# Pairwise dot products on one Trainium2 core: stores moved from SyncE's queue to ScalarE's, products written column by column, the last group packed apart

## The chip, the cores and the metric

The kernel runs on one core of one Trainium2 chip. The metric is the device time of one execution in microseconds (us). TensorE (PE), VectorE (DVE), ScalarE (ACT), GpSimd (POOL) and SyncE (SP) each run their own stream of instructions and meet through semaphores. A DMA is issued by an engine's sequencer and moved by 16 DMA engines that all queues of the core share.

## What is computed

```python
# x: (2048, 64, 128) float32
iu, ju = np.triu_indices(64, k=1)
gram = jnp.einsum('bfd,bgd->bfg', x, x)   # 64 x 64 dot products for each of 2048 batches
return gram[:, iu, ju]                    # (2048, 2016) float32
```

For each of 2048 batches all 64 feature vectors of length 128 are multiplied with each other, and the 2016 products above the diagonal are kept, row after row. 67.1 MB are read and 16.5 MB are written.

## The kernel before

**Units.** A unit is 16 batches, one load of 512 KB. There are 128 units. TensorE, ScalarE and VectorE handle them in order.

- SyncE loads unit k into `x_sb`, a ring of 8 slots (`XS`, L151). Slot k % 8 is free when TensorE has transposed unit k - 8 (semaphore `transposed`, L150).
- TensorE transposes a unit in 16 pieces of 64 x 64 from `x_sb` into the PSUM tile `xt_ps` (L177). A unit fills two of its four slots (`TS`), so two units fit. Before it starts unit k it waits, at L172, until ScalarE has moved both halves of unit k - 2 (semaphore `moved`).
- ScalarE copies each half from `xt_ps` to `xt_sb` (`move_half`, L216), two copies of 128x512 a unit.
- TensorE multiplies each batch's 128x64 tile with itself into `gram_ps` (L190). It works in pairs of units: transposes of units k and k + 1, then products of units k - 2 and k - 1, for which both units must have been moved (L184). Each product is recorded as two matmuls, 32 records a unit. `gram_ps` has four slots of one unit (`GS`); in one slot a partition holds 8 batches x 64 products, and a product's 64 columns are written side by side.
- VectorE copies a unit's products from `gram_ps` to `gram_sb` (`evict_unit`, L243), then, after four units, transposes the group in blocks of 32 x 32 into `square` (L252). Its input there is read with b innermost, a step of 64 elements from one element to the next.

**Groups and stores.** Four units make a group (32 groups), two groups make a store (8 units, 16 stores). `square`, `upper` and `lower` have two slots (`QS`) that alternate from store to store. GpSimd packs the triangle of a store out of `square` into the rows `upper` and `lower` with 31 copies (`pack`, L122), each over both groups of the store. It packs stores 0 to 14; before store n it waits for the two groups (`swapped`, L135) and for the landing of store n - 2 (`stored`, L137). `upper` of one batch is 1520 elements, `lower` is 496.

A store is four DMAs (`store_half`, L105): `upper` for the partition halves h = 0 and 1, then `lower` for h = 0 and 1. In the kernel before they go out from SyncE's queue, in the stream of the loads: after the load of unit 8s + 7 of a turn of 16 units SyncE waits until the store of the same s in the turn before is packed (L143), issues its four DMAs, and goes on with the next load.

**The end.** The last store (15) is not packed by GpSimd. After each of its two groups VectorE packs `upper` (`pack_upper`, L259) and ScalarE packs `lower` (L231) of that group, each copy over one group only. VectorE does this between the transposes of the two groups. SyncE issues store 14, then for each group `lower` and `upper`.

Of the kernel before, what the change touches and what calls it, by code (L numbers as in the profile page):

```python
def build(nc, x, out):
# [4 lines left out]
    fp32 = mybir.dt.float32  # L6
    ALU = mybir.AluOpType
    P = 128
    BLK = 32
    B, F, D = x.shape  # L10
# [11 lines left out]
    PAIRS = UB // 2  # L22
    GU = BLK // PAIRS
    GROUPS = UNITS // GU
    SG = 2
    SU = SG * GU
    STORES = GROUPS // SG

    XS, TS, XTS, GS, QS = 8, 4, 4, 4, 2
# [21 lines left out]
    NP = len(BOTH)  # L51


    STORE_AT = 7

    x_units = x.rearrange("(u b) (g t) d -> u (b g) (t d)", b=UB, t=FPP)
    out_stores = out.rearrange("(s g b h) n -> s h b g n", g=SG, b=BLK, h=2)
# [1 line left out]
    with ExitStack() as ctx:  # L59
        def sb(name, shape):  # L60
            return ctx.enter_context(nc.sbuf_tensor(name, shape, fp32))

        def sem(name):
            return ctx.enter_context(nc.semaphore(name))

        x_sb = sb("x_sb", [P, XS, FPP * D])
        xt_sb = sb("xt_sb", [P, XTS, UB * F])
        gram_sb = sb("gram_sb", [P, 2, BLK, F])
        square = sb("square", [P, QS, SG, SQ])
        upper = sb("upper", [P, QS, SG, N0])  # L70
        lower = sb("lower", [P, QS, SG, N1])
        ident = sb("ident", [P, P])
        xt_ps = ctx.enter_context(nc.psum_tensor("xt_ps", [P, TS, FPP, HP], fp32))
        gram_ps = ctx.enter_context(nc.psum_tensor("gram_ps", [P, GS, PAIRS, F], fp32))

        ident_zeroed = sem("ident_zeroed")
        ident_ready = sem("ident_ready")
# [6 lines left out]
        evicted = sem("evicted")  # L84
        swapped = sem("swapped")
        packed = sem("packed")
        packed_up = [sem(f"packed_up{a}") for a in range(SG)]
        packed_low = [sem(f"packed_low{a}") for a in range(SG)]
        stored = [sem(f"stored{s}") for s in range(QS)]

        block = ctx.enter_context(nc.Block())
# [1 line left out]
        def known(turn):  # L93
            return isinstance(turn, int)
# [30 lines left out]
        def _(pool):  # L125
# [6 lines left out]
            for n in range(STORES - 1):  # L132
# [4 lines left out]
                    pool.wait_ge(stored[s], turn * 64)  # L137
                pack(pool, nc.gpsimd.tensor_copy, packed, n * NP if n else None, s, 0, SG, BOTH, 2)

        @block.sync  # L140
        def _(sp):
            def store(turn, s):
                sp.wait_ge(packed, (turn * QS + s + 1) * NP)  # L143
                for half in range(2):
                    store_half(sp, turn, s, 0, SG, half)

            def body(turn):
                for k in range(BODY):
                    if not (known(turn) and k < XS):
                        sp.wait_ge(transposed, 2 * (turn * BODY + k - XS + 1))  # L150
                    sp.dma_start(x_sb[:, k % XS, :], x_units[turn * BODY + k]).then_inc(loaded[k % XS], 16)  # L151
                    if k % SU == STORE_AT and not (known(turn) and turn == 0):
                        store(turn - 1, k // SU)

            turns(sp, body)

            t, s = TURNS - 1, QS - 1
            store(t, s - 1)
            for a in range(SG):
                sp.wait_ge(packed_low[a], len(LOWER))  # L160
                store_half(sp, t, s, a, a + 1, 1)
                sp.wait_ge(packed_up[a], len(UPPER))
                store_half(sp, t, s, a, a + 1, 0)
            for s in range(QS):
                sp.wait_ge(stored[s], 64 * (TURNS + (s == QS - 1) * (SG - 1)))

        @block.tensor
        def _(pe):
            def transpose_unit(turn, k):
                pe.wait_ge(loaded[k % XS], 16 * (turn * (PBODY // XS) + k // XS + 1))  # L170
                if not (known(turn) and turn * 2 * PBODY + 2 * k < TS):
                    pe.wait_ge(moved, turn * 2 * PBODY + 2 * k + 2 - TS)  # L172
                pe.sem_inc(begun, 1)
                for t in range(FPP):
                    for half in range(2):
                        p0 = half * HP
                        last = nc.tensor.transpose(xt_ps[:, (2 * k + half) % TS, t, :],  # L177
                                                   x_sb[p0:p0 + HP, k % XS, t * D:(t + 1) * D],
                                                   ident[p0:p0 + HP, p0:p0 + HP])
                        if t == FPP - 1:  # L180
                            last.then_inc(transposed, 1)

            def gram_unit(turn, k):
                pe.wait_ge(moved, 2 * (turn * PBODY + k + 1))  # L184
                if not (known(turn) and turn * PBODY + k < GS):
                    pe.wait_ge(evicted, turn * PBODY + k - GS + 1)
                for m in range(PAIRS):
                    for h in range(2):
                        xb = xt_sb[:, k % XTS, (2 * m + h) * F:(2 * m + h + 1) * F]
                        last = nc.tensor.matmul(gram_ps[h * F:(h + 1) * F, k % GS, m, :], xb, xb,  # L190
                                                start=True, stop=True)
                last.then_inc(grams, 1)

            def body(turn):
                for k0 in range(0, PBODY, STEP):
                    for k in range(k0, k0 + STEP):
                        transpose_unit(turn, k)
                    if not (known(turn) and turn * PBODY + k0 < STEP):
                        for k in range(k0 - STEP, k0):
                            gram_unit(turn, k)  # L200

            pe.wait_ge(ident_ready, 1)
            body(0)
            with pe.Fori(1, PTURNS) as turn:
                body(turn)
            for k in range(PBODY - STEP, PBODY):
                gram_unit(PTURNS - 1, k)

        @block.scalar
        def _(act):  # L210
            def move_half(turn, k, half):
                act.wait_ge(transposed, 2 * (turn * BODY + k) + half + 1)
                if half == 0 and not (known(turn) and turn * BODY + k < XTS):
                    act.wait_ge(grams, turn * BODY + k - XTS + 1)
                dst = xt_sb[:, k % XTS, half * HP * FPP:(half + 1) * HP * FPP].rearrange("d (c t) -> d c t", t=FPP)
                nc.scalar.copy(dst, xt_ps[:, (2 * k + half) % TS, :, :].rearrange("d t c -> d c t")).then_inc(moved, 1)  # L216

            def body(turn):
                for k in range(BODY):
                    for half in range(2):  # L220
                        move_half(turn, k, half)

            turns(act, body)


            t, s = TURNS - 1, QS - 1
            act.wait_ge(padded, 1)
            act.wait_ge(stored[s], t * 64)
            for a in range(SG):
                act.wait_ge(swapped, GROUPS - SG + a + 1)  # L230
                pack(act, nc.scalar.copy, packed_low[a], None, s, a, a + 1, LOWER, 1)  # L231

        @block.vector
        def _(dve):
            nc.vector.memset(square[:, :, :, HF * F:SQ], 0.0).then_inc(padded, 1)  # L235

            def evict_unit(turn, k):
                dve.wait_ge(grams, turn * BODY + k + 1)
                g = k // GU
                if k % GU == 0 and not (known(turn) and turn * BG + g < 2):  # L240
                    dve.wait_ge(swapped, turn * BG + g - 1)
                m = k % GU * PAIRS
                nc.vector.tensor_copy(gram_sb[:, g % 2, m:m + PAIRS, :], gram_ps[:, k % GS, :, :]).then_inc(evicted, 1)  # L243

            def swap_group(turn, g):
                for u in range(GU):
                    evict_unit(turn, g * GU + u)
                dve.wait_ge(evicted, (turn * BG + g + 1) * GU)
                s, a = g // SG, g % SG
                if a == 0 and not (known(turn) and turn == 0):  # L250
                    dve.wait_ge(packed, (turn * QS + s - QS + 1) * NP)
                nc.vector.transpose(square[:, s, a, 0:HF * F].rearrange("p (j i) -> p j i", j=F),  # L252
                                    gram_sb[:, g % 2, :, :].rearrange("p b j -> p j b")).then_inc(swapped, 1)

            def body(turn):
                for g in range(BG):
                    swap_group(turn, g)

            def pack_upper(a):  # L259
                dve.wait_ge(padded, 1)  # L260
                dve.wait_ge(swapped, GROUPS - SG + a + 1)
                dve.wait_ge(stored[QS - 1], (TURNS - 1) * 64)  # L262
                pack(dve, nc.vector.tensor_copy, packed_up[a], None, QS - 1, a, a + 1, UPPER, 1)

            body(0)
            with dve.Fori(1, TURNS - 1) as turn:
                body(turn)
            for g in range(BG):
                swap_group(TURNS - 1, g)
                if g >= BG - SG:  # L270
                    pack_upper(g - (BG - SG))


_IN = "r_x"
# [17 lines left out]
```

## Time and profile before

| | us |
|---|---|
| median of 3 runs | 273.17 (273.15 to 275.33) |
| the profiled execution, its own time | 270.61 |
| span of that execution, first to last instruction | 268.8 |

| engine | busy us | share of the span |
|---|---|---|
| TensorE, matmul | 218.2 | 81% |
| VectorE | 213.8 | 80% |
| GpSimd | 172.8 | 64% |
| ScalarE | 142.1 | 53% |
| DMA engines (mean of 16) | - | 86% |

Times in the rows below are from one profiled execution, in us from the start of its span, unless marked ns. Names are `out<-in` with the kernel's tiles; SPq is SyncE's sequencer, which issues DMAs. TensorE's granted clock (PEclk) is 1.00 at 2.4 GHz and 0.50 at 1.2 GHz; over the whole span it averages 0.933. Issuing a DMA is not counted as busy time of an engine.

### The profile page before, as it was taken

The numbers are of one execution on the slowest core, as the hardware profiler recorded it, in microseconds if no ns is written. First come the engines' busy times: TensorE is split into PE (matmuls) and PEld (weight loads), VectorE is DVE, ScalarE is ACT, GpSimd is POOL, SyncE is SP. The second block draws the span as 40 slices with busy tenths as digits, with TensorE's granted clock in tenths as the row PEclk, the third lists the DMA queues.
The fourth block names the chain that finished last, engine by engine and source line by source line (L and its number), as shares of the span: only waits on it lengthen the run. The fifth ranks groups of instructions, "written<-read, shape, count | busy, mean of one in ns | idle before, by whom it ended". The sixth has DMA issues, their size and how long they took to land.

```text
span 268.8 us, 15059 instructions
## 1 busy us (share of the span) xinstructions
PE 218.2 (81%) x6144; PEld 206.8 (77%) x6144; DVE 213.8 (80%) x195; ACT 142.1 (53%) x289; POOL 172.8 (64%) x501
## 2 busy tenths in 40 slices
PE   3896799798978999599978999598979999699000
PEld 2886799698978999599968999597968989698000
DVE  0275799779894999669993999699894999589993
ACT  3554466545553656436643666455645656455423
POOL 1000595929797497928897497939596596919700
PEclk9999999889997999989997999999997999899855
DMA  7998846999999998899899998999989998990162
GB/s 272 418 408 313 310 163 161 331 406 313 376 261 410 338 382 275 318 416 367 331 249 390 391 412 241 324 420 339 396 265 404 333 397 256 354 407 13 40 191 77
DMA packets 23629, 83.79 MB, mean 312 GB/s; under 512 B 3136, under 2 KB 5184, under 8 KB 23616
## 3 DMA queue, kind: packets, MB, share of 16 engines
q1 hardware_dynamic: 23616, 83.64, 86.4%
q8 instruction: 6, 0.10, 0.1%
q14 instruction: 7, 0.06, 0.1%
HBM read 67.11 MB, written 16.52 MB: 311 GB/s over the span
## 4 chain that ended last, share of the span: by engine, by line
POOL 26%; PE 24%; DVE 19%; DMA 15%; SPq 9%; issue 5%; ACT 0%; DVEq 0%; POOLq 0%
POOL upper L122 17%; PE gram_ps L190 16%; DMA x_sb<-x 15%; DVE square L252 12%; POOL lower L122 8%; SPq L105 8%; PE xt_ps L177 8%; DVE upper L122 4%; DVE gram_sb L243 4%; SPq L151 2%; ACT xt_sb L216 0%; SPq L150 0%; DVEq L262 0%; POOLq L135 0%
## 5 line engine op out<-in xcount | busy, mean ns | idle before, releaser
L216 ACT COPY xt_sb<-xt_ps 128x512 f32<-128x512 f32 x256 | 132.7, 598 | 111.0 <-PE xt_ps L177 110.7
L122 POOL COPY upper<-square 128x252 f32<-128x252 f32 (+16 forms) x255 | 133.6, 524 | 79.9 <-DVE square L252 79.9
L190 PE MATMUL gram_ps<-xt_sb 128*64 128x64 f32 x4096 | 142.1, 231 | 1.7 <-issue 1.7
L190 PEld LDWEIGHTS gram_ps<-xt_sb 128*64 128x64 f32 x4096 | 133.1, 145 | 6.5 <-issue 2.0
L252 DVE STREAM_TRANSPOSE square<-gram_sb 128x2048 f32<-128x2048 f32 x32 | 124.7, 3897 | 2.4 <-POOL upper L122 0.2
L243 DVE COPY gram_sb<-gram_ps 128x512 f32<-128x512 f32 x128 | 81.7, 679 | 46.7 <-PE gram_ps L190 46.7
L177 PE MATMUL xt_ps<-ident,x_sb 64*128 64x64 f32 x2048 | 83.9, 231 | 28.2 <-DMA x_sb<-x 23.4
L177 PEld LDWEIGHTS xt_ps<-ident,x_sb 64*128 64x128 f32 x2048 | 73.7, 143 | 34.7 <-issue 31.0
L122 POOL COPY lower<-square 128x124 f32<-128x124 f32 (+3 forms) x240 | 75.8, 316 | 0.0
L122 ACT COPY lower<-square 128x62 f32<-128x62 f32 (+15 forms) x32 | 8.0, 251 | 10.8 <-DVE square L252 9.8
L122 DVE COPY upper<-square 128x126 f32<-128x126 f32 (+16 forms) x34 | 9.8, 288 | 1.3
L216 ACT ACT_TABLE_LOAD x1 | 1.3, 1283 | 0.7 <-PEq L285 0.7
L235 DVE MEMSET square<- 128x128 f32 x1 | 0.2, 165 | 0.8 <-PEq L285 0.8
L128 POOL TENSOR_SCALAR_AFFINE_SELECT ident<-ident 128x128 f32<-128x128 f32 x1 | 0.3, 293 | 0.2 <-POOL ident L126 0.2
L126 POOL MEMSET ident<- 128x128 f32 x1 | 0.2, 205 | 0.3 <-POOLq L285 0.3
L285 POOL MEMSET const-float32-0.0<- 128x1 f32 x1 | 0.1, 100 | 0.2 <-issue 0.2
L285 POOL MEMSET const-bfloat16-1.0<- 128x1 bf16 x1 | 0.1, 103 | 0.0
L285 POOL MEMSET const-uint8-127<- 128x1 uint8 x1 | 0.1, 103 | 0.0
L285 POOL MEMSET const-float32-1.0<- 128x1 f32 x1 | 0.1, 100 | 0.0
## 6 DMA issues: line engine op xcount, KB each, us to landing
x_sb<-x SPq DMA_DIRECT2D x128, 512.0 KB, 7.1
out<-upper SPq DMA_DIRECT2D x30, 380.0 KB, 4.4
out<-lower SPq DMA_DIRECT2D x30, 124.0 KB, 4.2
out<-upper SPq DMA_DIRECT2D x4, 190.0 KB, 2.4
out<-lower SPq DMA_DIRECT2D x4, 62.0 KB, 1.8
```

Of the source, the lines that this page charges most:

```text
L105: eng.dma_start(out_stores[turn * QS + s, h, :, g0:g1, cols], rows[q0:q0 + BLK, s, g0:g1, :]).then_inc(stored[s], 16)
L122: copy(dst, src).then_inc(done, 1)
L126: nc.gpsimd.memset(ident[:, :], 0.0).then_inc(ident_zeroed, 1)
L128: nc.gpsimd.affine_select(out=ident[:, :], in_=ident[:, :], compare_op=ALU.not_equal, fill=1.0, base=0, pattern=[[-1, P]], channel_multipl ...
L151: sp.dma_start(x_sb[:, k % XS, :], x_units[turn * BODY + k]).then_inc(loaded[k % XS], 16)
L177: last = nc.tensor.transpose(xt_ps[:, (2 * k + half) % TS, t, :], x_sb[p0:p0 + HP, k % XS, t * D:(t + 1) * D], ident[p0:p0 + HP, p0:p0 + HP])
L190: last = nc.tensor.matmul(gram_ps[h * F:(h + 1) * F, k % GS, m, :], xb, xb, start=True, stop=True)
L216: nc.scalar.copy(dst, xt_ps[:, (2 * k + half) % TS, :, :].rearrange("d t c -> d c t")).then_inc(moved, 1)
L235: nc.vector.memset(square[:, :, :, HF * F:SQ], 0.0).then_inc(padded, 1)
L243: nc.vector.tensor_copy(gram_sb[:, g % 2, m:m + PAIRS, :], gram_ps[:, k % GS, :, :]).then_inc(evicted, 1)
L252: nc.vector.transpose(square[:, s, a, 0:HF * F].rearrange("p (j i) -> p j i", j=F), gram_sb[:, g % 2, :, :].rearrange("p b j -> p j b")).t ...
L285: nc = bacc.Bacc("TRN2", target_bir_lowering=False, num_devices=1)
```

## The change

The diff has four parts.

1. SyncE's loop only loads. The four DMAs of a store go out from ScalarE's stream, in its loop after `move_half` of unit 8s + 6 of a turn, again with the store of the same s of the turn before. ScalarE waits there for `packed`. Stores 0 to 13 go this way; stores 14 and 15 stay on SyncE after its loop.
2. `gram_ps` and `gram_sb` are laid out with the batch innermost. A product's 64 columns are written to PSUM with a step of 8 elements (32 bytes). The eviction reads one run of 512 and writes 64 runs of 8 elements, 32 elements apart. The transpose of a group reads one run of 2048 elements; its output is as before.
3. The last store: its first group is packed by GpSimd (31 copies over one group) after store 14, its second group by ScalarE (`lower`) and VectorE (`upper`) after the last transpose. VectorE no longer packs between the last two groups.
4. SyncE's end: store 14, then the first group's four DMAs when GpSimd has packed it, then `lower` and `upper` of the second group.

```diff
-    STORE_AT = 7
+    STORE_AT = SU - 2
...
-        gram_sb = sb("gram_sb", [P, 2, BLK, F])
+        gram_sb = sb("gram_sb", [P, 2, F, BLK])
...
-        gram_ps = ctx.enter_context(nc.psum_tensor("gram_ps", [P, GS, PAIRS, F], fp32))
+        gram_ps = ctx.enter_context(nc.psum_tensor("gram_ps", [P, GS, F, PAIRS], fp32))
...
+            pool.wait_ge(swapped, GROUPS - 1)
+            pool.wait_ge(stored[QS - 1], (TURNS - 1) * 64)
+            pack(pool, nc.gpsimd.tensor_copy, packed, (STORES - 1) * NP, QS - 1, 0, SG - 1, BOTH, 2)
+
         @block.sync
         def _(sp):
-            def store(turn, s):
-                sp.wait_ge(packed, (turn * QS + s + 1) * NP)
-                for half in range(2):
-                    store_half(sp, turn, s, 0, SG, half)
-
             def body(turn):
                 for k in range(BODY):
...
                     sp.dma_start(x_sb[:, k % XS, :], x_units[turn * BODY + k]).then_inc(loaded[k % XS], 16)
-                    if k % SU == STORE_AT and not (known(turn) and turn == 0):
-                        store(turn - 1, k // SU)
...
             t, s = TURNS - 1, QS - 1
-            store(t, s - 1)
-            for a in range(SG):
-                sp.wait_ge(packed_low[a], len(LOWER))
-                store_half(sp, t, s, a, a + 1, 1)
-                sp.wait_ge(packed_up[a], len(UPPER))
-                store_half(sp, t, s, a, a + 1, 0)
+            sp.wait_ge(packed, (STORES - 1) * NP)
+            for half in range(2):
+                store_half(sp, t, s - 1, 0, SG, half)
+            sp.wait_ge(packed, STORES * NP)
+            for half in range(2):
+                store_half(sp, t, s, 0, SG - 1, half)
+            sp.wait_ge(packed_low, len(LOWER))
+            store_half(sp, t, s, SG - 1, SG, 1)
+            sp.wait_ge(packed_up, len(UPPER))
+            store_half(sp, t, s, SG - 1, SG, 0)
...
-                        last = nc.tensor.matmul(gram_ps[h * F:(h + 1) * F, k % GS, m, :], xb, xb,
+                        last = nc.tensor.matmul(gram_ps[h * F:(h + 1) * F, k % GS, :, m], xb, xb,
...
+            def store(turn, s):
+                act.wait_ge(packed, (turn * QS + s + 1) * NP)
+                for half in range(2):
+                    store_half(act, turn, s, 0, SG, half)
+
             def body(turn):
                 for k in range(BODY):
                     for half in range(2):
                         move_half(turn, k, half)
+                    if k % SU == STORE_AT and not (known(turn) and turn == 0):
+                        store(turn - 1, k // SU)
...
-            act.wait_ge(stored[s], t * 64)
-            for a in range(SG):
-                act.wait_ge(swapped, GROUPS - SG + a + 1)
-                pack(act, nc.scalar.copy, packed_low[a], None, s, a, a + 1, LOWER, 1)
+            act.wait_ge(swapped, GROUPS)
+            act.wait_ge(stored[QS - 1], (TURNS - 1) * 64)
+            pack(act, nc.scalar.copy, packed_low, None, QS - 1, SG - 1, SG, LOWER, 1)
...
-                nc.vector.tensor_copy(gram_sb[:, g % 2, m:m + PAIRS, :], gram_ps[:, k % GS, :, :]).then_inc(evicted, 1)
+                nc.vector.tensor_copy(gram_sb[:, g % 2, :, m:m + PAIRS], gram_ps[:, k % GS, :, :]).then_inc(evicted, 1)
...
                 nc.vector.transpose(square[:, s, a, 0:HF * F].rearrange("p (j i) -> p j i", j=F),
-                                    gram_sb[:, g % 2, :, :].rearrange("p b j -> p j b")).then_inc(swapped, 1)
+                                    gram_sb[:, g % 2, :, :]).then_inc(swapped, 1)
...
-                if g >= BG - SG:
-                    pack_upper(g - (BG - SG))
+            dve.wait_ge(swapped, GROUPS)
+            dve.wait_ge(stored[QS - 1], (TURNS - 1) * 64)
+            pack(dve, nc.vector.tensor_copy, packed_up, None, QS - 1, SG - 1, SG, UPPER, 1)
```

## Rows read from the trace of the kernel before

**Rows 1.** Waits of SyncE's queue and of TensorE: us in total, times, longest.

```profile
SPq L105 <- POOL upper L122: 92.3, 15, 13.9
PE xt_ps L177 <- DMA x_sb<-x: 23.4, 20, 4.2
```

**Rows 2.** The chain that ended last, one store and the load behind it: start, us, what.

```profile
101.49 0.37 POOL upper L122
...
107.40 5.17 DMA x_sb<-x
```

**Rows 3.** Stretches: length, busy us (instructions) of each engine, PEclk, DMA share, GB/s.

```profile
15.00:45.00 30.00, 25.71 (x756) 24.22 (x753) 24.54 (x20) 15.97 (x33) 12.10 (x35) 1.00 0.76 269
...
112.00:117.00 5.00, 4.59 (x94) 4.35 (x89) 0.69 (x1) 2.15 (x4) 3.61 (x15) 0.66 1.00 397
...
173.00:180.00 7.00, 6.99 (x208) 6.70 (x208) 4.87 (x3) 3.99 (x9) 3.02 (x13) 1.00 1.03 419
```

**Rows 4.** Timeline, 113 to 129 us: start, us, engine, line, operation [idle before].

```profile
113.34 3.61 PE L190 MATMUL gram_ps<-xt_sb 128*64 128x64 f32 x64
...
120.05 1.22 PE L177 MATMUL xt_ps<-ident,x_sb 64*128 64x64 f32 x32
120.80 2.05 ACT L216 COPY xt_sb<-xt_ps 128x512 f32<-128x512 f32 x4 [1.11 <-PE xt_ps L177]
...
121.21 2.08 PE L190 MATMUL gram_ps<-xt_sb 128*64 128x64 f32 x64
121.53 2.50 DVE L243 COPY gram_sb<-gram_ps 128x512 f32<-128x512 f32 x4
...
123.22 1.22 PE L177 MATMUL xt_ps<-ident,x_sb 64*128 64x64 f32 x32
...
124.16 4.00 DVE L252 STREAM_TRANSPOSE square<-gram_sb 128x2048 f32<-128x2048 f32 x1
```

**Rows 5.** Timeline of SyncE's queue, one store with idle DMA engines, another at 176.

```profile
41.49 0.90 SPq L105 DMA_DIRECT2D out<-upper  x2
...
42.57 1.02 SPq L105 DMA_DIRECT2D out<-lower  x1
...
43.78 1.41 SPq L105 DMA_DIRECT2D out<-lower  x1
...
176.19 0.89 SPq L105 DMA_DIRECT2D out<-upper  x2
177.25 1.80 SPq L105 DMA_DIRECT2D out<-lower  x2
```

**Rows 6.** TensorE's timeline at two stalls: start, us [idle before and its releaser].

```profile
22.58 0.46 PE L177 MATMUL xt_ps<-ident,x_sb 64*128 64x64 f32 x8 [2.55 <-issue]
...
111.57 0.71 PE L177 MATMUL xt_ps<-ident,x_sb 64*128 64x64 f32 x16 [2.56 <-DMA x_sb<-x]
112.70 0.71 PE L177 MATMUL xt_ps<-ident,x_sb 64*128 64x64 f32 x16 [0.41 <-DMA x_sb<-x]
```

**Rows 7.** GpSimd's groups by form: x count | busy us, mean ns of one.

```profile
L122 POOL COPY upper<-square 128x252 f32<-128x252 f32 x15 | 9.6, 637 | 79.9 <-DVE square L252 79.9
L122 POOL COPY lower<-square 128x2 f32<-128x2 f32 x15 | 3.0, 201 | 0.0
```

**Rows 8.** Timeline of the end, 241 us to the last instruction.

```profile
241.45 0.65 POOL L122 COPY upper<-square 128x252 f32<-128x252 f32 x1 [5.41 <-DVE square L252]
...
244.16 3.95 PE L190 MATMUL gram_ps<-xt_sb 128*64 128x64 f32 x128
...
247.93 6.08 DVE L122 COPY upper<-square 128x126 f32<-128x126 f32 x17
...
253.20 0.29 POOL L122 COPY upper<-square 128x64 f32<-128x64 f32 x1
...
260.14 4.80 DVE L122 COPY upper<-square 128x126 f32<-128x126 f32 x17
...
265.48 0.90 SPq L105 DMA_DIRECT2D out<-upper  x2
```

More of the change, by code:

```diff
@@ L86, in build @@
         packed = sem("packed")
-        packed_up = [sem(f"packed_up{a}") for a in range(SG)]
-        packed_low = [sem(f"packed_low{a}") for a in range(SG)]
+        packed_up = sem("packed_up")
+        packed_low = sem("packed_low")
         stored = [sem(f"stored{s}") for s in range(QS)]
@@ L151, in body @@
                     sp.dma_start(x_sb[:, k % XS, :], x_units[turn * BODY + k]).then_inc(loaded[k % XS], 16)
-                    if k % SU == STORE_AT and not (known(turn) and turn == 0):
-                        store(turn - 1, k // SU)
             turns(sp, body)
             t, s = TURNS - 1, QS - 1
-            store(t, s - 1)
-            for a in range(SG):
-                sp.wait_ge(packed_low[a], len(LOWER))
-                store_half(sp, t, s, a, a + 1, 1)
-                sp.wait_ge(packed_up[a], len(UPPER))
-                store_half(sp, t, s, a, a + 1, 0)
+            sp.wait_ge(packed, (STORES - 1) * NP)
[8 more added lines that the diff above has]
+            store_half(sp, t, s, SG - 1, SG, 0)
             for s in range(QS):
-                sp.wait_ge(stored[s], 64 * (TURNS + (s == QS - 1) * (SG - 1)))
+                sp.wait_ge(stored[s], 64 * (TURNS + (s == QS - 1)))
         @block.tensor
@@ L221, in body @@
                         move_half(turn, k, half)
+                    if k % SU == STORE_AT and not (known(turn) and turn == 0):
+                        store(turn - 1, k // SU)
             turns(act, body)
-            t, s = TURNS - 1, QS - 1
             act.wait_ge(padded, 1)
-            act.wait_ge(stored[s], t * 64)
-            for a in range(SG):
-                act.wait_ge(swapped, GROUPS - SG + a + 1)
-                pack(act, nc.scalar.copy, packed_low[a], None, s, a, a + 1, LOWER, 1)
+            act.wait_ge(swapped, GROUPS)
+            act.wait_ge(stored[QS - 1], (TURNS - 1) * 64)
+            pack(act, nc.scalar.copy, packed_low, None, QS - 1, SG - 1, SG, LOWER, 1)
         @block.vector
@@ L257, in body @@
                     swap_group(turn, g)
[L259 to L263, printed above, removed]
             body(0)
-            with dve.Fori(1, TURNS - 1) as turn:
+            with dve.Fori(1, TURNS) as turn:
                 body(turn)
-            for g in range(BG):
-                swap_group(TURNS - 1, g)
-                if g >= BG - SG:
-                    pack_upper(g - (BG - SG))
+            dve.wait_ge(padded, 1)
+            dve.wait_ge(swapped, GROUPS)
+            dve.wait_ge(stored[QS - 1], (TURNS - 1) * 64)
+            pack(dve, nc.vector.tensor_copy, packed_up, None, QS - 1, SG - 1, SG, UPPER, 1)
 _IN = "r_x"
```

## The prediction, made before the changed kernel was run

> **What bounds the kernel now.** I read the waits first. SyncE's queue stands 92.3 us in front of the stores' DMAs until GpSimd has packed them, and TensorE waits 23.4 us for loads [rows 1]. The chain joins the two: GpSimd's last copies of a pack, then a load that is issued only now and takes 5.2 us to matter [rows 2]. The loads are queued behind a wait that is not theirs. The reader is to see a cycle here: pack, store, load, transposes, products, pack. Of TensorE's 23.4 us, 4.2 are the first load; the other 19.2 lie in the loop.
>
> These stalls also cost clock. In the stretch after one of them TensorE's mean granted clock is 0.66, part of it at 1.2 GHz, and a pair of units' products takes 3.61 us against 2.08 at 2.4 GHz [rows 3, 4]: 1.5 us lost. There are six such stretches before the last products, 9 us in all.
>
> Between stalls nearly everything runs at one pace. TensorE goes round in 3.17 us for two units (120.05 to 123.22), so four units take 6.34; VectorE needs 2.50 for four evictions and 4.00 for a transpose, 6.5 for the same four units; ScalarE's four copies take 2.05 of 3.17 [rows 4]. DMA moves up to 419 GB/s [rows 3], which is 200 us for 83.8 MB. GpSimd's pack of a store lasts 12.0 us, 241.45 to 253.49 [rows 8], of 12.7 that eight units take.
>
> TensorE's last product ends at 244.16 + 3.95 = 248.1 and the span at 268.8: an end of 20.7 us. In it VectorE packs for 6.1 us before it evicts the last group, then packs again for 4.8 [rows 8].
>
> **Part 1a: SyncE only loads.** The 19.2 us of waiting and the 9 us of slow clock go, if nothing takes their place. TensorE's end falls from 248.1 to 219.9. Loads then need 8 units of lead only, and DMA at 200 us lies below. This is the whole gain of the loop, and it is an upper bound.
>
> **Part 1b: four DMAs on ScalarE, 14 times.** The wait for `packed` should be over when ScalarE reaches it: pack n starts about 9 to 11 us after unit 8n + 6 is begun (products 4 units' time behind, eviction, transpose), lasts 12, and is wanted 16 units later, at least 25 us. The issuing is what costs. On SyncE's queue a store's issues last from 41.49 to 43.78 + 1.41 = 45.19, 3.7 us, with no load in flight; the shortest of the 15 lasted 2.9 (176.19 to 179.05) [rows 5]. The two `upper` are quick and the two `lower` wait. No row shows an issue on ScalarE. I take SyncE's 3.7; the lower bound is four quick ones, 2 x 0.90 + 0.2 = 2.0; the upper bound is a store that also takes turns with loads, which I price below as a rival.
>
> What is behind it: unit 8s + 7's two copies, the second unit of a pair. With t = 0 at a pair's first transpose, ScalarE starts at 0.75 and has both first copies started by about 0.9. If the sequencer issues while they run, the issues end at 4.6 and unit 7 is moved at 4.6 + 1.1 = 5.7. TensorE wants it for the second unit of the next pair, at 3.17 + 0.61 = 3.8 [rows 4]. So TensorE loses 1.9 us, and nothing pays it back since TensorE is then the pace. 14 x 1.9 = 26.6 us. If the sequencer waits for the first copies to end (1.8), it is 2.8 each, 39 us; with 2.9 us of issuing 1.1 each, 15 us; with 2.0 it is 0.2 each, 3 us.
>
> The Trainium skill speaks against the move: by "Perfetto Trace Analysis", DMA Instruction - HWDGE, a sequencer is held while its descriptors are generated, and the generator is locked and shared with the other issuing queue. By that rule the term would not fall below the 26.6 us, and could exceed it where a load is being issued. The rows show the holding (1.0 to 1.4 us for a `lower` [rows 5]) but, with one queue, no sharing.
>
> Clock: a stall of 2.55 us by itself at 22.58 left the clock at 1.00 through 15 to 45 us; the six slow stretches follow stalls in two pieces, such as 2.56 and 0.41 [rows 3, 6]. The new stall is a single one of 1.9, so I charge nothing, with 14 x 1.5 = 21 us as the upper bound.
>
> **Part 2: layout.** The transpose takes 4.0 us for 2048 elements with a step of 64. Nearest row for a contiguous read: the evictions, 2.50 us for the same number [rows 4]. I take 2.5; the other bound is 4.0, no gain. VectorE's four units then cost 5.0 instead of 6.5. In the forecast TensorE needs 6.34 + 0.95, so VectorE is covered either way and this is worth nothing in the loop; were TensorE free of stalls, a transpose left at 4.0 would cost 0.2 us a group, 5 us. The eviction writes 64 runs of 32 bytes; I leave it at 0.62 us; at double it would be 5 + 2.5 = 7.5 per group, just above TensorE's pace.
>
> The matmuls' strided writes are the unknown. In 2.08 us each half of the partitions receives 32 records x 64 = 2048 columns, one per 1.0 ns. ScalarE reads PSUM with a step of 64 elements at 2048 elements in 2.05 us, also 1.0 ns [rows 4]. So one element an access in PSUM is known to go at just the rate that is needed, and I take 0. The upper bound is two accesses per column: 2.1 us more per pair, 131 us.
>
> The Trainium skill, "SBUF - State Buffer", Door 1, says that PSUM's lines hold two fp32 values and that "any non-contiguous PSUM access pattern significantly slows down matmuls". By it the change would be slower; this is a rival below.
>
> **Parts 3 and 4: the end.** Count from TensorE's last product, E. Pack 14 ends near E + 1 (two groups' swap at about E - 12 to E - 10, plus 12.0), and store 13, issued before E, lands by about E + 2. GpSimd then packs the first group of store 15: half the elements, same 31 copies. By form 252 elements take 637 ns and 2 take 201, 1.74 ns each [rows 7]; 2016 fewer save 3.5, so 12.0 - 3.5 = 8.5, to E + 10.2. VectorE and ScalarE finish the second group before (0.7 + 2.5 + 4.8 = E + 8). SyncE issues four, 1.8, and four more, 1.8 (0.90 per two), and the last lands 2.4 after the issues end, as from 266.4 to 268.8 [rows 8]. E + 16.2 against E + 20.7: 4.5 us gained. The end is now GpSimd's.
>
> **Sum.** 219.9 + 26.6 + 16.2 = 262.7 us of span, against 268.8. The profiled execution took 270.6, 1.8 more than its span, and the median run 2.6 more than that; so 267.1, about 2% less than 273.2.
>
> **The rivals.**
> - Issuing from ScalarE is nearly free (2.0 us a store, or its copies have more slack than I count). Then 219.9 + 3 + 16.2 = 239 us of span, 243 us; GpSimd's 12.0 of 12.7 and DMA's 200 us still fit, barely. For it: two of four issues are quick wherever they stand. Against: all 15 stores in the trace took 2.9 or more. 0.25.
> - ScalarE's hold is dearer: issues share with loads (4.5 us a store gives 2.7 a stall, 38 us), or stalls bring the clock down (up to 21 us). Span 274 to 284, 279 to 288 us. For it: loads now flow all the time, and six of the old stalls did lower the clock. 0.18.
> - The other side by one mechanism: strided products in PSUM. If a column costs two accesses, TensorE's pair is 5.3 us, 64 x 2.1 = 131 us more, and ScalarE's hold is hidden in it: 219.9 + 131 + 16.2 = 367 us, 371. At the pace of the 1.2 GHz row (3.61 for 2.08) it is 98 us, 338. It decides as soon as it costs 6.1 / 64 = 0.1 us per pair. Against it: the equality of 1.0 ns above. 0.15.
>
> **Chances and range.** The forecast's own case has 0.42 and reaches from 255 (2.9 us of issuing) to 279 (no overlap with the copies). Faster by over 1%, under 270.4: the free issue, 0.25, and 0.30 of the forecast's case, 0.55. Within 1%, to 275.9: 0.13. Slower: the rest of that case and the other two, 0.32. One per cent is about what a measurement of this kernel can tell from no change. The range leaves out the strided case and little else: 240 to 290.
>
> **What would show it.** Right: no SyncE wait for GpSimd in the loop; ScalarE's queue with four issues of 0.35, 0.35, 1.0 and 1.4 us per store; TensorE idle about 1.9 us once per eight units, released by ScalarE, at the second unit of a pair; transposes near 2.5 us; products 2.08 us a pair; the end on GpSimd, 16 us after the last product. Wrong: products above 2.1 us at full clock (rival three), no TensorE stall behind ScalarE (rival one), a clock mean below 0.93 or issues above 4 us a store (rival two), ScalarE waiting for `packed`.

## The result: slower, 282.1 us against 273.2

| | kernel before | changed kernel |
|---|---|---|
| median | 273.16 us (10 runs) | 282.06 us (278.67 to 283.65, 10 runs) |
| ratio to before | | 1.035, 95% interval 1.029 to 1.041 |
| profiled execution, its own time | 270.61 us | 283.92 us |
| profiled execution, its span | 268.8 us | 282.1 us |
| mean granted clock of TensorE | 0.933 | 0.908 |
| TensorE's last product ends | 248.1 | 266.8 |

Of each kernel some executions are slower than others; the ratios and intervals here and below are of those within 1.5% of the fastest, the medians are of all. The profiled execution of the kernel before lies 2.5 us below its median and that of the changed kernel 1.9 us above, so the spans differ by 13.3 us where the medians differ by 8.9.

The engines' busy times, from the page of the changed kernel, and its transpose of a group:

```profile
PE 224.3 (79%) x6144; PEld 212.5 (75%) x6144; DVE 161.4 (57%) x178; ACT 137.8 (49%) x273; POOL 177.8 (63%) x534
...
L259 DVE STREAM_TRANSPOSE square<-gram_sb 128x2048 f32<-128x2048 f32 x32 | 74.0, 2312 | 2.6 <-POOL upper L122 0.2
```

VectorE gave up 52 us of work: a transpose takes 2.3 us where it took 4.0 [rows 4]. The kernel is slower all the same, so VectorE was not what set its pace. The waits of the changed kernel (waiting engine and line, what it waited for, us in total, times, longest) say what did:

```profile
SPq L150 <- PE xt_ps L179: 164.5, 77, 4.1
...
PE xt_ps L179 <- issue: 32.8, 14, 3.3
PE xt_ps L179 <- DMA x_sb<-x: 6.2, 4, 4.1
PE gram_ps L192 <- ACT xt_sb L218: 1.9, 1, 1.9
```

SyncE waits only for free slots, as it should, and TensorE's 19.2 us of load waits in the loop are gone (6.2 us are left, at the start). In their place stand 14 waits behind ScalarE's stores: 13 before transposes, put down to "issue" (the fourteenth "issue" wait, 1.5 us at 22.5, is before the first store), and the 1.9 us before the last products. One of them, with what ScalarE and its queue (ACTq) do at that time, from the timeline of the changed kernel:

```profile
111.08 1.22 PE L179 MATMUL xt_ps<-ident,x_sb 64*128 64x64 f32 x32
...
111.83 0.59 ACT L218 COPY xt_sb<-xt_ps 128x512 f32<-128x512 f32 x1 [1.11 <-PE xt_ps L179]
...
112.15 0.34 ACTq L105 DMA_DIRECT2D out<-upper  x1
...
112.23 2.09 PE L192 MATMUL gram_ps<-xt_sb 128*64 128x64 f32 x64
112.31 0.59 ACT L218 COPY xt_sb<-xt_ps 128x512 f32<-128x512 f32 x1
112.65 0.37 ACTq L105 DMA_DIRECT2D out<-upper  x1
...
113.18 3.69 ACTq L105 DMA_DIRECT2D out<-lower  x2
...
114.27 0.71 PE L179 MATMUL xt_ps<-ident,x_sb 64*128 64x64 f32 x16
...
117.05 2.05 ACT L218 COPY xt_sb<-xt_ps 128x512 f32<-128x512 f32 x4 [4.15 <-issue]
118.19 0.96 PEld L179 LDWEIGHTS xt_ps<-ident,x_sb 64*128 64x128 f32 x16 [3.35 <-issue]
118.22 1.12 PE L179 MATMUL xt_ps<-ident,x_sb 64*128 64x64 f32 x16 [3.24 <-issue]
119.27 3.68 PE L192 MATMUL gram_ps<-xt_sb 128*64 128x64 f32 x64
...
122.88 1.81 PE L179 MATMUL xt_ps<-ident,x_sb 64*128 64x64 f32 x32
```

ScalarE starts the first unit's two copies, and its queue issues the store from 112.15 to 116.87, the copies still running. Only then come the second unit's copies. TensorE transposes the first unit of the next pair (114.27), then stands for 3.24 us. After it the clock is at half: products take 3.68 us for 2.09, transposes 1.81 for 1.22. The stretches say the same (length, busy us of PE, PEld, DVE, ACT, POOL, PEclk, DMA share, GB/s):

```profile
112.00:117.00 5.00, 2.98 (x90) 2.71 (x86) 3.48 (x3) 0.90 (x2) 5.00 (x17) 1.00 1.00 312
117.00:125.00 8.00, 6.78 (x124) 6.51 (x126) 2.66 (x3) 4.10 (x9) 2.19 (x10) 0.57 0.66 240
```

Over the 14 stores in the loop ScalarE's queue is held 54.5 us, 3.89 us a store (4.3 to 4.8 for the first store of a turn, 2.8 to 3.7 for the second), and TensorE stands 33.1 us behind it, about the hold less 1.5 us each time. Up to the last product the clock is at 1.2 GHz for 37.5 us, by the trace's clock records, against 20.5 before.

The end, from the timeline of the changed kernel:

```profile
265.65 1.15 PE L192 MATMUL gram_ps<-xt_sb 128*64 128x64 f32 x32 [1.86 <-ACT xt_sb L218]
...
267.57 2.31 DVE L259 STREAM_TRANSPOSE square<-gram_sb 128x2048 f32<-128x2048 f32 x1
267.58 0.39 POOL L122 COPY upper<-square 128x126 f32<-128x126 f32 x1 [0.33 <-DMA out<-lower]
...
269.97 5.52 DVE L122 COPY upper<-square 128x126 f32<-128x126 f32 x17
...
275.81 0.23 POOL L122 COPY upper<-square 128x32 f32<-128x32 f32 x1
276.06 0.79 SPq L105 DMA_DIRECT2D out<-upper  x2
...
278.78 0.90 SPq L105 DMA_DIRECT2D out<-upper  x2
```

From the last product, 266.8, it takes 15.3 us, where it took 20.7 [rows 8]. GpSimd ends last, 0.55 us after VectorE (276.04 against 275.49).

### The profile page after: what moved, and what is told of

Its sections match the earlier page's. It is cut to its first block, busy times and chain, and to the rows that moved or that the text cites. A ratio compares the mean times of both kernels' runs of the same rounds, so it can differ in the third digit from the quotient of the medians.

```text
span 282.1 us, 15081 instructions
## 1 busy us (share of the span) xinstructions
PE 224.3 (79%) x6144; PEld 212.5 (75%) x6144; DVE 161.4 (57%) x178; ACT 137.8 (49%) x273; POOL 177.8 (63%) x534
## 4 chain that ended last, share of the span: by engine, by line
PE 77%; issue 13%; DMA 4%; POOL 3%; ACTq 1%; SPq 0%; POOLq 0%; ACT 0%
PE gram_ps L192 49%; PE xt_ps L179 28%; DMA x_sb<-x 3%; POOL upper L122 2%; DMA out<-lower 2%; POOL lower L122 1%; ACTq L105 1%; SPq L150 0%; POOLq L59 0%; ACT xt_sb L218 0%; ACTq L221 0%; POOLq L113 0%
## 5 line engine op out<-in xcount | busy, mean ns | idle before, releaser
L122 POOL COPY upper<-square 128x252 f32<-128x252 f32 (+20 forms) x272 | 136.3, 501 | 97.5 <-DVE square L259 97.2
L192 PE MATMUL gram_ps<-xt_sb 128*64 128x64 f32 x4096 | 145.7, 234 | 3.6 <-ACT xt_sb L218 1.9
L250 DVE COPY gram_sb<-gram_ps 128x512 f32<-128x512 f32 x128 | 84.6, 678 | 110.0 <-PE gram_ps L192 109.8
L192 PEld LDWEIGHTS gram_ps<-xt_sb 128*64 128x64 f32 x4096 | 136.3, 148 | 8.7 <-issue 2.1
L179 PE MATMUL xt_ps<-ident,x_sb 64*128 64x64 f32 x2048 | 86.8, 236 | 39.0 <-issue 32.8
L179 PEld LDWEIGHTS xt_ps<-ident,x_sb 64*128 64x128 f32 x2048 | 76.2, 148 | 45.5 <-issue 41.0
L122 POOL COPY lower<-square 128x124 f32<-128x124 f32 (+19 forms) x256 | 77.9, 304 | 0.0
L259 DVE STREAM_TRANSPOSE square<-gram_sb 128x2048 f32<-128x2048 f32 x32 | 74.0, 2312 | 2.6 <-POOL upper L122 0.2
L122 ACT COPY lower<-square 128x62 f32<-128x62 f32 (+15 forms) x16 | 4.1, 253 | 4.8 <-DVE square L259 4.4
L122 DVE COPY upper<-square 128x126 f32<-128x126 f32 (+16 forms) x17 | 5.0, 292 | 0.6
```

The lines of the kernel that those rows point to most:

```text
L122: copy(dst, src).then_inc(done, 1)
L192: last = nc.tensor.matmul(gram_ps[h * F:(h + 1) * F, k % GS, :, m], xb, xb, start=True, stop=True)
L250: nc.vector.tensor_copy(gram_sb[:, g % 2, :, m:m + PAIRS], gram_ps[:, k % GS, :, :]).then_inc(evicted, 1)
```

## The experiments

Each is the changed kernel with the edit shown, unless it names another. Times are medians; ratios are to the kernel before in the same job. e1 to e4, e5 to e8 and e9 to e12 were timed in three jobs on three chips; their medians for the kernel before are 272.1, 273.0 and 271.4 us, so a difference of 1 us between jobs says nothing.

**e1, the stores back on SyncE.**

```diff
 # scalar: the call of store() behind move_half is gone; sync:
                     sp.dma_start(x_sb[:, k % XS, :], ...)
+                    if k % SU == 7 and not (known(turn) and turn == 0):
+                        store(turn - 1, k // SU)
```

> The changed kernel with one part undone: stores 0 to 13 go out from SyncE again, behind the load of unit 8s + 7, as in the kernel before; layout and end stay changed. Theory (ScalarE's hold at the DMA issues and the slow clock behind it make the change slower): the 33 us of TensorE stalls behind ScalarE go, the load stalls of before come back (19 us, less some 1.6 us of shorter transpose in each pack's chain), and the shorter end of 15 us against 21 stays: 255 to 266 us, below the kernel before at 273. Rival (the layout or the new end makes it slower): 280 us or more.

256.4 us, ratio 0.947 (0.938 to 0.956), as the theory has it. So layout and end together are a gain over the kernel before, and it was the move to ScalarE that lost. TensorE waits for loads again, a little less than before:

```profile
PE xt_ps L186 <- DMA x_sb<-x: 21.1, 23, 4.3
```

Most of this gain is in the loop: the last product ends at 236.8 us, 11.3 earlier than before, and the end is 3.3 shorter. The loop differs from that of the kernel before in the layout alone, and 6.8 us of it are at 1.2 GHz against 20.5. So with the stores on SyncE the layout was worth something in the loop, where the prediction had put it at nothing; how much of it is the shorter transpose in each pack's chain was not separated.

**e2, one unit later.** The four DMAs behind unit 8s + 7.

```diff
-    STORE_AT = SU - 2
+    STORE_AT = SU - 1
```

> The changed kernel with ScalarE's four DMAs one unit later, behind unit 8s + 7, the second unit of TensorE's pair, not between the two. Theory: the hold of 3.9 us stays, but what waits behind it is now unit 8s + 8, wanted later; per store the stall falls from 2.4 to about 1.1 us, 14 times, and with it some slow clock: 250 to 266 us. Rival (the stores' traffic beside the loads, not ScalarE's place in the pair, costs the time): no change, 279 us or more.

238.1 us, ratio 0.878 (0.870 to 0.885): 44 us less than the changed kernel by one unit of place. The theory had the sign and far too small a size. Its engines' busy times, and its timeline at one store:

```profile
PE 208.2 (88%) x6144; PEld 198.2 (84%) x6144; DVE 161.0 (68%) x178; ACT 137.0 (58%) x273; POOL 179.4 (76%) x534
...
96.80 1.22 PE L179 MATMUL xt_ps<-ident,x_sb 64*128 64x64 f32 x32
...
98.38 0.37 ACTq L105 DMA_DIRECT2D out<-upper  x1
98.50 0.60 ACT L218 COPY xt_sb<-xt_ps 128x512 f32<-128x512 f32 x1
...
99.39 1.66 ACTq L105 DMA_DIRECT2D out<-lower  x2
...
99.99 1.21 PE L179 MATMUL xt_ps<-ident,x_sb 64*128 64x64 f32 x32
...
101.13 2.09 PE L192 MATMUL gram_ps<-xt_sb 128*64 128x64 f32 x64
101.22 2.06 ACT L218 COPY xt_sb<-xt_ps 128x512 f32<-128x512 f32 x4 [1.62 <-PE xt_ps L179]
```

The queue is issuing while the pair's last copies run, and the next pair's units are not there before 100.7. The hold ends at 101.05, so ScalarE is 0.5 us late, and its slack per pair is 1.1. I had let the hold begin after the copies, and had kept it at 3.9 us; it is 2.6 here. With the stalls all of the slow clock before the last product went too. That last product ends at 217.6 us, 49.2 earlier than in the changed kernel. Of these, 33.1 are TensorE's idle time (9.4 against 42.5), and 16.1 are its busy time, 208.2 against 224.3 for the same matmuls: the price of 37.5 us at 1.2 GHz.

**e3, one DMA at a time.**

```diff
+            def store_part(turn, s, part):      # one of the four DMAs; waits for packed if part == 0
...
-                    if k % SU == STORE_AT and not (known(turn) and turn == 0):
-                        store(turn - 1, k // SU)
+                    if k % SU >= SU - 4 and not (known(turn) and turn == 0):
+                        store_part(turn - 1, k // SU, k % SU - (SU - 4))
```

> The changed kernel with the four DMAs of a store spread: one behind each of units 8s + 4 to 8s + 7 on ScalarE. Theory (the hold is a backlog of four issues in a row, longer than ScalarE's slack of about 1.1 us per pair; one at a time takes 0.35 us): TensorE no longer waits for ScalarE, the clock stays high, 236 to 248 us. Rival one (an issue of `lower` takes 1.1 us or more wherever it stands): 245 to 258 us. Rival two (two queues of DMAs hinder each other): TensorE waits for loads, above 255 us.

236.8 us, ratio 0.872 (0.862 to 0.882), as the theory has it, though not every issue takes 0.35 us: the fourth DMA's take 0.32 to 1.26, and there the copies have room for it. One stretch of 140 us:

```profile
60.00:200.00 140.00, 139.62 (x4208) 133.25 (x4202) 106.34 (x111) 89.52 (x175) 124.03 (x362) 1.00 1.02 408
```

TensorE is busy for 139.6 of 140 us at full clock and DMA moves 408 GB/s. No idle time of TensorE is left to take from the loop; a faster one would need cheaper matmuls, and the DMA engines, busy throughout as well, might then be the limit.

**e4, stores on SyncE but late.**

```diff
 # sync; no store() on scalar
+                    if k % SU == 4:
+                        back, s = (1, 0) if k // SU else (2, 1)
+                        if not (known(turn) and turn < back):
+                            store(turn - back, s)
...
 # the second turn is unrolled too; the last of these stores follows the loop
```

> The changed kernel with the stores on SyncE, but each store issued 5 units later than in the kernel before (behind the load of unit 8s + 4 of the next store), when GpSimd has long packed it. Theory (in the kernel before only the wait for the pack in front of the loads cost time, not the issuing on SyncE, which has 8 units of lead): no TensorE stall of over 0.5 us in the loop, clock near 1.00, 236 to 248 us. Rival (one queue of loads and stores is itself the limit, the loads are late behind 1 MB of store): 255 to 270 us with TensorE waiting for loads.

239.2 us, ratio 0.881 (0.874 to 0.889), against 256.4 in e1. No second queue was needed. The kernel before lost its 19 us of load waits by where its wait for the pack stood, 5 units too early, and not by sharing a queue.

**e5 and e6, the four DMAs behind units 8s + 4 and 8s + 5.**

```diff
-    STORE_AT = SU - 2
+    STORE_AT = SU - 4      # e5; e6: SU - 3
```

> The changed kernel with ScalarE's four DMAs two units earlier, behind unit 8s + 4, again the first unit of a TensorE pair. Theory (what matters is whether the hold falls between the two units of a pair): the same stall as in the changed kernel, 14 times 1.4 to 3.3 us, 275 to 288 us. Rival (what matters is which unit of the eight it is, by the pack's or a load's timing): 238 to 260 us.

> The changed kernel with ScalarE's four DMAs one unit earlier, behind unit 8s + 5, the second unit of a pair. Theory (place in the pair): as with the unit 8s + 7, no TensorE stall behind ScalarE above 0.3 us, 236 to 241 us. Rival (place among the eight): more than 250 us.

e5, between the units of a pair: 263.5 us (259.2 to 266.1), ratio 0.964 (0.947 to 0.981). e6, behind a pair: 237.0 us, ratio 0.878 (0.869 to 0.888). The place in the pair decides whether there is a stall at all, as e2 had it. But e5 is 18 us better than the changed kernel and misses its forecast. Its traced execution took 265.2 us. TensorE's waits in e5:

```profile
PE xt_ps L179 <- ACT xt_sb L218: 23.8, 15, 2.3
```

One hold in the timeline of e5, and the transposes that come late behind it:

```profile
104.59 0.32 ACTq L105 DMA_DIRECT2D out<-upper  x1
...
105.58 1.77 ACTq L105 DMA_DIRECT2D out<-lower  x2
...
108.75 0.71 PE L179 MATMUL xt_ps<-ident,x_sb 64*128 64x64 f32 x16 [1.35 <-ACT xt_sb L218]
```

The holds are shorter, 3.07 us against 3.89. What is missing are the fourth issues of 2.0 to 2.5 us, which the changed kernel has in every first store of a turn and e5 in none. The stalls are again the hold less about 1.4 us, 23.1 us in all for 33.1, and fewer of them bring the clock down (23.9 us at 1.2 GHz before the last product). How many do differs between executions of this one kernel: its fastest, 259.2 us, had a mean granted clock of 0.972, the traced one 0.938.

**e7, the old layout where TensorE is free** (on e2), **and e8, the old layout in the changed kernel.**

```diff
-        gram_sb = sb("gram_sb", [P, 2, F, BLK])
+        gram_sb = sb("gram_sb", [P, 2, BLK, F])
 # and gram_ps, the matmul's output, the eviction and the transpose's input to match
```

> ScalarE's four DMAs behind unit 8s + 7 (238 us before), with gram_ps, gram_sb and the transpose's read laid out as in the kernel before. Theory (with TensorE free of stalls VectorE is the pace at 6.5 us per four units against 6.34): 0.2 us a group, 5 us, and 1.6 us at the end: 243 to 248 us, transposes 3.9 us. Rival (GpSimd's 12 us of 12.7 is the next limit and the later transposes push it): 250 to 262 us. If the layout is worth nothing in the loop: 238 to 241.

> The changed kernel with ScalarE's four DMAs where the change has them, and the old layout. Theory (the layout is covered by TensorE's stalls in the loop, and worth nothing or a little at the end): 281 to 286 us against 282. Rival (the column writes hinder TensorE in a way the trace does not show): clearly below 278 us.

e8: 282.0 us, the changed kernel's 282.1 again: in the change the layout is worth nothing, and its column writes cost nothing. e7: 238.7 us against 238.1, where I expected 5 to 10 more. VectorE's 6.5 us for four units over TensorE's 6.34 would have cost that. In e7 the transposes take 3.93 us and VectorE is busy for nearly the whole loop, yet TensorE hardly waits:

```profile
L259 DVE STREAM_TRANSPOSE square<-gram_sb 128x2048 f32<-128x2048 f32 x32 | 125.8, 3933 | 2.6 <-POOL upper L122 0.3
L179 PE MATMUL xt_ps<-ident,x_sb 64*128 64x64 f32 x2048 | 82.1, 231 | 9.0 <-DMA x_sb<-x 5.2 <-issue 2.5 <-ACT xt_sb L218 0.9
```

And the stretch of e7 that was shown for e3:

```profile
60.00:200.00 140.00, 139.49 (x4203) 133.02 (x4200) 138.09 (x110) 90.37 (x176) 125.72 (x362) 1.00 1.02 410
```

VectorE is busy for 138.1 of 140 us, about 6.3 us of each 6.34, and so just keeps up. The difference between two nearly equal paces, added up from rounded rows of one stretch (2.50 and 4.00), was not there.

**e9, strided transposes too** (on e2).

```diff
-        xt_ps = ... [P, TS, FPP, HP]
+        xt_ps = ... [P, TS, HP, FPP]
-                        last = nc.tensor.transpose(xt_ps[:, (2 * k + half) % TS, t, :],
+                        last = nc.tensor.transpose(xt_ps[:, (2 * k + half) % TS, :, t],
 # and ScalarE's copy reads xt_ps in the order in which it lies
```

> ScalarE's four DMAs behind unit 8s + 7 (238 us), and TensorE's transposes written to PSUM with a step of 8 elements too, so that ScalarE's copies read one run. The transposes pass 32 pieces of 64 columns in 1.15 us, twice the rate of the products per column. If one element an access in PSUM goes at 1.0 ns a column, 16 pieces per partition half x 64... the 2048 columns of a pair need 2.05 us in place of 1.15: 64 x 0.9 = 58 us more, about 295 us. If strided writes cost TensorE nothing at all: 236 to 240 us.

238.0 us against 238.1. The rows are those of the contiguous layout within 0.01 us, for the strided writes and for ScalarE's now contiguous read:

```profile
118.78 1.22 PE L179 MATMUL xt_ps<-ident,x_sb 64*128 64x64 f32 x32
119.52 2.05 ACT L218 COPY xt_sb<-xt_ps 128x512 f32<-128x512 f32 x4 [1.04 <-PE xt_ps L179]
119.93 2.09 PE L192 MATMUL gram_ps<-xt_sb 128*64 128x64 f32 x64
```

**e10, two and two.** `upper` behind unit 8s + 6, `lower` behind unit 8s + 7.

```diff
+                    if k % SU >= SU - 2 and not (known(turn) and turn == 0):
+                        for part in range(2):
+                            store_part(turn - 1, k // SU, 2 * (k % SU - (SU - 2)) + part)
```

> The changed kernel with only the two `upper` DMAs behind unit 8s + 6, between the units of a pair, and the two `lower` behind unit 8s + 7. Theory (only the length of the hold between the units counts: 0.9 us is within ScalarE's slack of 1.1 us): 236 to 242 us. Rival (any DMA issued between the units delays the second one's copies by a fixed cost): 250 us or more.

242.6 us, ratio 0.896 (0.884 to 0.908). The two `upper` between the units do no harm. The two `lower`, one unit later, are slow still (0.3 to 1.0, then 0.7 to 2.4 us) and reach into the next pair: 10 waits for ScalarE of 0.7 us at most. A `lower` can be slow one unit behind the two `upper` too. The time is a little over its forecast of 236 to 242.

**e12, `lower` first.** Same place as in the change, the same four DMAs.

```diff
-                for half in range(2):
+                for half in (1, 0):
                     store_half(act, turn, s, 0, SG, half)
```

> The changed kernel with the two `lower` DMAs of a store issued before the two `upper`, in the same place. If the slow issues (1.1 and 0.4 to 2.4 us) are slow because they are third and fourth in a row, with the large transfers in front, two small ones in front make the last two quicker: hold 2 to 3 us, 250 to 275 us. If `upper` holds the queue by its own size, the fourth is slow: unchanged, 278 to 286 us.

244.1 us, ratio 0.904 (0.894 to 0.913): 38 us less than the change, by the order of four DMAs.

```profile
99.99 0.34 ACTq L105 DMA_DIRECT2D out<-lower  x1
...
100.49 0.37 ACTq L105 DMA_DIRECT2D out<-lower  x1
101.02 0.83 ACTq L105 DMA_DIRECT2D out<-upper  x2
...
103.19 0.72 PE L179 MATMUL xt_ps<-ident,x_sb 64*128 64x64 f32 x16 [0.38 <-issue]
```

All 56 issues take 0.32 to 0.45 us. The hold is 1.89 us a store and the stall 0.4: hold less 1.5, as in the change. The clock holds too, at 1.2 GHz for 3.4 us only before the last product, early on.

It is quicker than the 250 to 275 expected. The order cures the slow issues here, but `upper` in front does not always make them. With `upper` first, all four issues took 0.5 us or less in 4 of 14 stores of e2, in 10 of e6 and in 9 of e4; in the changed kernel, e5 and e10 in none. Nor does a slow issue need a load beside it. In the changed kernel the last loads are issued from 241.97 to 242.90. Behind them the second `lower` at 243 still takes 2.4 us, and of the last store, at 261, the two take 1.1 and 1.4:

```profile
241.97 0.93 SPq L150 DMA_DIRECT2D x_sb<-x  x2
...
243.02 3.72 ACTq L105 DMA_DIRECT2D out<-lower  x2
...
261.63 2.71 ACTq L105 DMA_DIRECT2D out<-lower  x2
```

In the other direction, the load that SyncE issues at 115.17, in the midst of the slow `lower` issues of 113.18 to 116.87, takes 0.33 us.

**e11, the best version.** e3 with the last four DMAs of the second group issued before those of the first.

```diff
+            sp.wait_ge(packed_low, len(LOWER))
+            store_half(sp, t, s, SG - 1, SG, 1)
+            sp.wait_ge(packed_up, len(UPPER))
+            store_half(sp, t, s, SG - 1, SG, 0)
             sp.wait_ge(packed, STORES * NP)
             for half in range(2):
                 store_half(sp, t, s, 0, SG - 1, half)
```

> The kernel with the four DMAs spread over units 8s + 4 to 8s + 7 (237 us), and at the end the second group's four DMAs issued before the first group's, since VectorE and ScalarE finish packing before GpSimd. Expected: four issues of 1.8 us leave the end of the chain, 234 to 236 us. Rival (DVE or ScalarE end later than GpSimd): no change.

234.3 us (233.7 to 234.5), ratio 0.867 (0.862 to 0.872), 2.5 us less than e3: 13% less time than the kernel before, 16% less than the changed one by the two ratios. The end lasts 15.0 us for 17.1 in e3.

## Why the prediction was wrong

The forecast was 267 us and slightly faster; the time is 282 us and 3.5% slower. It lies inside the range, and it is the case of the second rival (279 to 288 us, chance 0.18), by its clock and not by its sharing with loads. In spans, 262.7 was forecast and 282.1 measured, 19.4 more. By the steps of the prediction:

- **The clock, "I charge nothing": wrong, and this is the step that failed.** In the changed kernel 37.5 us up to the last product run at 1.2 GHz, and they cost 16.1 us, by TensorE's busy time against e2. That is 16.1 of the 19.4; the bound was stated as 21. In e5 and e8 the same difference is 11.3 us for 23.9 and 17.7 for 41.0. The term rested on one stall of 2.55 us that left the clock alone, against six stalls "in two pieces" that did not. The trace of before did not bear that rule out: the stall at 171.7 to 173.0 was in two pieces too, 2.35 and 0.59, and the stretch behind it is at 1.00 [rows 3]. And the single early stall, again 2.55 us long, was followed by 1.2 GHz in e7 (the second line is the stretch from 22 us; 0.50 is PEclk):

```profile
22.45 0.69 PE L179 MATMUL xt_ps<-ident,x_sb 64*128 64x64 f32 x8 [2.55 <-issue]
...
22.00:28.00 6.00, 5.55 (x96) 5.32 (x98) 1.86 (x3) 1.24 (x3) 0.00 (x0) 0.50 0.64 231
```

- **The size of the stalls: too small, by 6.5 us.** 33.1 us for 26.6. The hold was taken as 3.7 us, from SyncE's queue; ScalarE's takes 3.89. The rule used was stall = hold less 1.8 (3.7 gives 1.9); measured is hold less 1.4 to 1.5, in the change, in e5 and in e12. The fourth issue of 2.0 to 2.5 us in every second store was in no row of before, where it was 1.5 at most.
- **The free loop, 219.9 us to the last product: 2.3 us too long.** With ScalarE's hold out of the way it takes 217.6 (e2), 217.2 (e3), 217.5 (e6). That e2's span of 236.0 equals 219.9 + 16.2 is luck: its end is 18.4.
- **The end: right to 1 us in the changed kernel**, 15.3 for 16.2, on GpSimd. It leans on the stalls: with 11.3 us for a pack and 14 to 18 us between two, GpSimd had finished pack 14 at 0.4 us after the last product. In e2, at 12.7 us between two, it does so 4.3 us after it, and the end is 3.1 us longer.
- **The wait for `packed`: right.** In the changed kernel GpSimd has finished each pack 7.1 to 11.7 us before ScalarE issues it.
- **The place of the stall: right.** TensorE stands at the second unit of the next pair, the copies overlap the issuing.
- **Layout: right for this kernel.** Column writes cost nothing (2.09 us against 2.08; e8), the transpose takes 2.3 us for the 2.5 I took, and both together are worth nothing here. That it would be worth 5 us with TensorE free was wrong (e7: 0.6).
- **From span to time.** I added 4.4 us, 1.8 for the profiled execution and 2.6 to the median. The 1.8 was right; the profiled execution of the changed kernel lies above the median, not below it, so that its span and the median are both 282.1.

The sum in spans: 217.6 + 33.1 + 16.1 + 15.3 = 282.1. Three slips had no weight: 64 x 2.1 in the third rival is 134, not 131; a pack is 33 copies (17 of `upper`, 16 of `lower`), not 31; and the pack of 12.0 us was the longest of 15, the others took 11.3 to 11.6.

The first rival, issuing nearly free at 243 us, is e12: the same change with the four DMAs in another order takes 244.1 us. The ground against it was misread. I wrote that all 15 stores in the trace of before took 2.9 us or more. One took 2.7 (from 115.78), and one had four quick issues and lasted 1.93 us, the `upper` in front as always:

```profile
146.07 0.89 SPq L105 DMA_DIRECT2D out<-upper  x2
147.13 0.87 SPq L105 DMA_DIRECT2D out<-lower  x2
```

Two rules of the Trainium skill were drawn on:

- **Stepped PSUM access** (the Trainium skill, "SBUF - State Buffer", Door 1: it slows matmuls significantly) was the third rival, 0.15. The trace disagrees here: neither the products nor, in e9, the transposes got slower with a step of 8 elements.
- **The held sequencer** (the Trainium skill, "Perfetto Trace Analysis", DMA Instruction - HWDGE: a sequencer is free again only when the descriptors of its DMA are made, by a generator that one queue locks at a time). The first half agrees: ScalarE's next copy comes after 4.15 us of idle time, when its queue has issued. For the sharing the runs give little: slow issues come with no load beside them, a load issued in their midst takes 0.33 us, and e12 issues beside the same loads at 0.32 to 0.45 us each.

What stays open is why a `lower` is issued slowly behind two `upper` of 380 KB in most stores and quickly in some, and why the fourth issue takes 2.0 to 2.5 us in the first store of a turn behind unit 6 and not behind unit 4. The runs show that it does; they do not show the mechanism. What decides whether a stall of 1.3 to 3.3 us is followed by 1.2 GHz is open too: in the changed kernel the stall of 1.62 us before 198.5 was, and that of 2.10 before 102.1 was not.

## What to carry to other kernels

Before a DMA is moved to a compute engine's queue, lay its hold beside that engine's slack at that very place: here 3.9 us between the two units of a pair put the last product 49 us later than behind the pair (e2). One by one (e3) the same four DMAs put it no later than there, and small ones first (e12) 6 us later. Price a regular stall of TensorE with the clock that it loses; a single stall that went unpunished is no evidence. And when loads queue behind a wait, first try to put the wait where it is long over (e4): it gave nearly the whole gain on the old queue, 239.2 us against 236.8 in e3.

## What the hardware showed that I had not expected

- The time of a DMA issue varies with what stands before it on the queue. On ScalarE's queue, behind unit 8s + 6, a `lower` of 124 KB takes 0.32 to 0.42 us in front of the two `upper` of 380 KB (e12) and 0.4 to 2.5 us behind them (the changed kernel, the third always over 1.0); an `upper` behind two `lower` takes 0.32 to 0.45. It is not a fixed price: behind unit 8s + 5 (e6), `upper` first, 10 of 14 stores had all four issues at 0.5 us or less.
- PSUM writes of TensorE with a step of 32 bytes go at full pace, for fp32 products (2.09 us for 64 records) and for transposes (1.22 us for 32).
- VectorE's 32 x 32 transpose of 2048 fp32 elements a partition takes 2.31 us from one contiguous run and 3.9 from a step of 256 bytes: the read's step costs 1.6 us.
- 1.2 GHz for 20.5 to 41.0 us of a loop cost TensorE 0.43 to 0.49 us per us at that level, by its busy time against e2.
